# Rounding scratch of the angle tables in PSUM, and 4x4 patches picked by one-hot matmuls, in a one-core vision layer

## The edit

The rounded turns go to PSUM in place of the SBUF scratch, for all three kinds of table. The 4x4 patches are no longer gathered: all 256 of their rows are loaded as they lie, VectorE makes a one-hot table by comparing the indices (loaded to every partition) with the row number, and 32 matmuls pick and turn them in place of 16 transposes. The gathers of the 2x2 patches start when their own indices are there. Some waits are added, since the banks of PSUM are shared.

```diff
+    put("row_no", p[:, None] + P * np.arange(2)[None, :])
...
-        id2 = sb("id2_sb", [P, 2], I32)
+        id2 = sb("id2_sb", [P, 2 * P], I32)
...
         @block.sync
-            sp.dma_start(id2[:, :], t["id2"]).then_inc(idx_in, 16)
-            sp.dma_start(id1[:, :], t["id1"]).then_inc(idx_in, 16)
-            sp.dma_start(id0[:, :], t["id0"]).then_inc(idx_in, 16)
+            sp.dma_start(id1[:, :], t["id1"]).then_inc(id1_in, 16)
+            sp.dma_start(id0[:, :], t["id0"]).then_inc(id0_in, 16)
...
         @block.gpsimd
-            pool.wait_ge(idx_in, 48)
-            for q in range(2):
-                nc.gpsimd.indirect_dma_start(raw2[:, q, :], None, t["px2"], bass.IndirectOffsetOnAxis(
-                    ap=id2[:, q:q + 1].bitcast(U32), axis=0)).then_inc(raw2_in, 16)
+            pool.wait_ge(id1_in, 16)
             for g in range(8):
                 nc.gpsimd.indirect_dma_start(raw1[:, g, :], None, t["px1"], bass.IndirectOffsetOnAxis(
                     ap=id1[:, g:g + 1].bitcast(U32), axis=0)).then_inc(raw1_in, 16)
+            pool.wait_ge(id0_in, 16)
...
         @block.scalar
             act.dma_start(cst[:, :], t["consts"]).then_inc(const_in, 16)
+            act.dma_start(id2[:, :], t["id2"].rearrange("p q -> (p q)").partition_broadcast(P)).then_inc(id2_in, 16)
+            act.dma_start(px2[:, :, :], t["px2"].rearrange("(k p) n -> p k n", p=P)).then_inc(px2_in, 16)
...
         @block.vector
+            def whole_turns(bank, n, m):
+
+                return pf[:, 512 * bank:512 * bank + n * m].rearrange("p (a b) -> p a b", b=m)
...
             dve.wait_ge(const_in, 16)
+            dve.wait_ge(id2_in, 16)
+            own.link(v.tensor_copy(scr_f[:, 0:2 * P], id2[:, :]))
+            own.inc(v.tensor_scalar(pick2[:, 0], scr_f[:, 0:2 * P], C["row_no"][:, 0:1], None, ALU.is_equal))
+            v.tensor_scalar(pick2[:, 1], scr_f[:, 0:2 * P], C["row_no"][:, 1:2], None, ALU.is_equal).then_inc(pick2_ready, 1)
+            own.sync()
             for k, steps in enumerate((1, 1, NT)):
                 turns(trig1[:, k], steps, 3 + k)
             own.sync()
-            fraction(trig1, view(scr_f, 0, [P, 3, D])[0],
-                     frac1_ready, 1)
+            fraction(trig1, whole_turns(4, 3, D), frac1_ready, 1)
...
-                fraction(ytab[:, k], view(scr_f, 0, [P, D, TB])[0], yfrac_ready, k + 1)
+                fraction(ytab[:, k], whole_turns(4, D, TB), yfrac_ready, k + 1)
...
-                fraction(xe[k], view(scr_f, 0, [P, XP, D])[0], xfrac_ready, k + 1)
+                fraction(xe[k], whole_turns(0, XP, D), xfrac_ready, k + 1)
...
+            dve.wait_ge(t2_sb, 1)
             for k in range(TA // XP):
                 part(k)
...
         @block.tensor
-            pe.wait_ge(raw2_in, 32)
+            pe.wait_ge(px2_in, 16)
+            pe.wait_ge(pick2_ready, 1)
             for q in range(2):
                 for b in range(B):
-                    k = (q * B + b) * P
-                    ins = nc.tensor.transpose(pf[0:48, k:k + P], raw2[:, q, b * 48:(b + 1) * 48], ident)
+                    at = (q * B + b) * P
+                    for k in range(2):
+                        ins = mm(pf[0:48, at:at + P], lhsT=px2[:, k, b * 48:(b + 1) * 48], rhs=pick2[:, k].rearrange("p (s q) -> p q s", q=2)[:, q],
+                                 start=k == 0, stop=k == 1)
             ins.then_inc(t2_ps, 1)
...
             pe.wait_ge(byb1_ready, 1)
+            pe.wait_ge(yfrac_ready, 2)
...
             pe.wait_ge(y2_sb, 1)
+            pe.wait_ge(xfrac_ready, 4)
```

More of the change, by code:

```diff
@@ L88 @@
 _WIDTHS = [("ident", P), ("ltri", P), ("iota_s", P), ("iota_b", NBLK), ("off", 6), ("ids", 2 * TILES),
-           ("valid", TILES), ("ew", NE), ("eidx", NE), ("sgn", B * TA), ("cmask", CG), ("regroup", P), ("row0", B), ("half0", B), ("ones", B), ("strips", B)]
+           ("valid", TILES), ("ew", NE), ("eidx", NE), ("sgn", B * TA), ("cmask", CG), ("regroup", P), ("row0", B), ("half0", B), ("ones", B), ("strips", B), ("row_no", 2)]
 COL = {}
@@ L283, in vit_layer @@
         kt_sb, at = view(wroom, at, [P, NG // 4, 2, 16])
+        pick2, at = view(wroom, at, [P, 2, 2 * P])
         assert at <= N_FC
@@ L300, in vit_layer @@
         scr_f, at = view(sroom, at, [P, XP * D])
-        raw2, at = view(sroom, at, [P, 2, B * 48])
+        px2, at = view(sroom, at, [P, 2, B * 48])
         raw1, at = view(sroom, at, [P, 8, B * 12])
@@ L404, in vit_layer @@
         x3_ps = ps[:, 4, 0:3 * P // 2].bitcast(F16)
-        idx_in, ssm_in, const_in, tokw_in = sem("idx_in"), sem("ssm_in"), sem("const_in"), sem("tokw_in")
+        pick2_ready, px2_in, id2_in = sem("pick2_ready"), sem("px2_in"), sem("id2_in")
+        id1_in, id0_in = sem("id1_in"), sem("id0_in")
+        ssm_in, const_in, tokw_in = sem("ssm_in"), sem("const_in"), sem("tokw_in")
         four_in, bound_taken = sem("four_in"), sem("bound_taken")
@@ L416, in vit_layer @@
         xhigh_ready, xlow_ready = sem("xhigh_ready"), sem("xlow_ready")
-        raw2_in, raw1_in = sem("raw2_in"), sem("raw1_in")
+        raw1_in = sem("raw1_in")
         byb1_ready, byb0_ready = sem("byb1_ready"), sem("byb0_ready")
```

## What the kernel has to compute

```python
def _level(x, idx, W, b, p, gp):
    Bsz, C, H, _ = x.shape
    h = H // p
    t = x.reshape(Bsz, C, h, p, h, p).transpose(0, 2, 4, 3, 5, 1).reshape(Bsz, h * h, p * p * C)
    t = t[:, idx]                       # idx is an input: 4096, 1024 or 256 rows
    t = t.reshape(Bsz, h * h // gp, gp * p * p * C)
    return t @ W.T + b
...
outs = [outs[0]] + [_interp_linear(o, n_tokens) for o in outs[1:]]
y = jnp.concatenate(outs, axis=-1) @ Wf.T + bf
...
dA = softplus(log_delta)[:, None] * (A_real + 1j * A_imag)          # 192 x 64
CB = C_mat * (exp(dA) - 1.0) / A * B_mat
K = einsum('dn,dnl->dl', CB, exp(dA[:, :, None] * arange(L))).real  # the filter
y = irfft(rfft(u, 2 * L) * rfft(K, 2 * L), 2 * L)[:, :L]
...
h = concatenate([cls_tok, tokens])
h = h + attn(layernorm(h))
h = h + moe(layernorm(h))               # 8 experts, top 2, gelu, 192 -> 768 -> 192
```

## Where the time went without the edit

| | us |
|---|---|
| median of 3 runs (lowest, highest) | 343.23 (342.81, 344.28) |
| profiled execution | 342.25 |
| its span | 340.4 |
| busy PE, PEld, DVE | 280.4, 214.9, 225.9 |
| busy ACT, POOL | 174.5, 186.7 |
| GpSimd begins its first gather (4x4 patches) | 6.29 |
| ScalarE begins on the second half of the 1x1 patches (L715) | 76.43 |
| TensorE begins to turn them (L1376) | 77.16 |

### Its profile

How to read it: one execution, slowest core, us unless ns; L and a number is a source line. 1 busy time by engine, 2 the same in 40 slices (tenths; PEclk the granted TensorE clock), 3 DMA queues, 4 the chain that set the end, 5 groups by cost and what they waited for, 6 DMA issues and landing times.

```text
span 340.4 us, 7286 instructions
## 1 busy us (share of the span) xinstructions
PE 280.4 (82%) x2432; PEld 214.9 (63%) x2432; DVE 225.9 (66%) x531; ACT 174.5 (51%) x270; POOL 186.7 (55%) x151
## 2 busy tenths in 40 slices
PE   0528739889999999439698999999999999999960
PEld 0418437777455656238376777788888788888740
DVE  4999997346799986799898854555454455444430
ACT  5969992155450467930487844444444444444420
POOL 3788887771201224502547666665766667666331
PEclk9975775999999999955999999999999999999995
DMA  4995550650605140842998223232332323232200
GB/s 124 295 278 203 191 194 10 203 191 1 162 1 164 22 140 2 274 147 66 303 297 230 38 29 59 32 50 43 44 55 35 54 44 43 45 45 28 23 2 0
DMA packets 22816, 35.45 MB, mean 104 GB/s; under 512 B 5350, under 2 KB 16092, under 8 KB 22782
## 3 DMA queue, kind: packets, MB, share of 16 engines
q1 hardware_dynamic: 13406, 26.77, 25.5%
q0 software_dynamic: 9088, 7.65, 14.6%
q10 hardware_dynamic: 288, 0.57, 0.6%
HBM read 29.39 MB, written 7.16 MB: 107 GB/s over the span
## 4 chain that ended last, share of the span: by engine, by line
PE 57%; POOL 17%; DMA 8%; DVE 8%; issue 6%; ACT 1%; POOLq 0%; SPq 0%; DVEq 0%
PE ps L1590 16%; POOL sroom L592 12%; PE ps L1605 10%; PE ps L1613 7%; PE ps L1507 6%; PE ps L1600 5%; PE ps L1466 5%; DMA sroom<-x_rows,idx 4%; POOL sroom L588 4%; DMA out<-sroom,idx 2%; PE ps L1582 2%; DMA id_sb<-id 1%; DVE wroom L1079 1%; PE ps L1571 1%; PE ps L1409 1%
## 5 line engine op out<-in xcount | busy, mean ns | idle before, releaser
L632 POOL DMA_INDIRECT out<-sroom,idx x40 | 64.3, 1607 | 51.8 <-DVE sroom L1289 33.5
L1590 PE MATMUL ps<-wroom,sroom 128*128 x400 | 71.6, 326 | 3.3 <-issue 2.7
L1296 DVE SCALAR_TENSOR_TENSOR sroom<-ps,wsc,sroom 128x768 f16<-128x768 f32 x40 | 40.7, 1017 | 37.5 <-ACT sroom L877 37.5
L623 POOL DMA_INDIRECT sroom<-x_rows,idx x40 | 46.4, 1161 | 29.8 <-DVE idx L1264 17.9
L877 ACT ACTIVATE sroom<-ps,wsc 128x768 f16<-128x768 f32 x40 | 36.0, 901 | 51.0 <-PE ps L1613 51.0
L873 ACT ACTIVATE sroom<-ps,wsc 128x768 f32<-128x768 f32 x40 | 36.1, 902 | 42.6 <-PE ps L1590 42.5
L1590 PEld LDWEIGHTS ps<-wroom,sroom 128*128 128x128 f16 x400 | 38.1, 98 | 26.5 <-issue 5.1
L592 POOL DMA_INDIRECT sroom<-px,id_sb x32 | 42.1, 1317 | 9.8 <-issue 9.8
L1605 PE MATMUL ps<-wroom,sroom 128*128 x480 | 46.5, 247 | 0.2 <-DVE sroom L1296 0.2
L1605 PEld LDWEIGHTS ps<-wroom,sroom 128*128 128x128 f16 x480 | 37.5, 98 | 3.2 <-issue 0.5
L1289 DVE TENSOR_SCALAR sroom<-ps,gate 128x192 f32<-128x192 f32 x40 | 16.7, 417 | 31.6 <-PE ps L1605 30.1
(11 more groups left out here) (271 smaller groups left out, 470.0 us busy)
## 6 DMA issues: line engine op xcount, KB each, us to landing
stage<-w_fc SPq DMA_DIRECT2D x5, 512.0 KB, 7.6
stage<-w_proj SPq DMA_DIRECT2D x5, 512.0 KB, 4.2
stage<-w_proj SPq DMA_DIRECT2D x4, 576.0 KB, 5.6
uroom<-w_fc SPq DMA_DIRECT2D x4, 512.0 KB, 8.7
uroom<-w_proj SPq DMA_DIRECT2D x4, 512.0 KB, 4.2
x_rows<-sroom SPq DMA_DIRECT2D x2, 800.0 KB
sroom<-w_fc SPq DMA_DIRECT2D x4, 384.0 KB, 4.9
sroom<-w_fc SPq DMA_DIRECT2D x8, 192.0 KB, 4.9
```

Of the source, the lines that this page charges most:

```text
L623: nc.gpsimd.indirect_dma_start(xs[:, r, :], None, x_rows, bass.IndirectOffsetOnAxis(ap=idx[:, i:i + 1].bitcast(U32), axis=0), bounds_check ...
L632: nc.gpsimd.indirect_dma_start(out_rows, bass.IndirectOffsetOnAxis(ap=idx[:, i:i + 1].bitcast(U32), axis=0), o_sb[:, i % O_RING, :], None, ...
L1296: v.scalar_tensor_tensor(out=hl[:, par].rearrange("p (k n) -> p k n", k=2), in0=ps[:, 2:4, 0:H // 2], scalar=h_scale, in1=hh[:, par].rearr ...
L1590: ins = mm(ps[:, half, 0:H // 2], lhsT=x3[:, par, x * P:(x + 1) * P], rhs=fc16[:, bass.ds(e * H + (w * N_FC + half * (H // 2)), H // 2)], ...
```

## Timing with the edit

The kernel now needs 1.9% more time.

The changed kernel takes 349.53 us (median of 4, 348.98 to 349.78) against 343.02 us (341.85 to 344.28) for the kernel before, measured together: a ratio of 1.0187, 95% interval 1.0159 to 1.0215. It is slower by 6.5 us. Of the 19 runs of the kernel before that stand beside the experiments further down, one was slow (444.32 us, with a granted clock of 0.65) and enters no ratio.

A forecast was written before the change was run, and what follows sets the result against it. Two chains run until about 77 us, the gathers last by 0.6 us over VectorE's chain through ScalarE and TensorE. That chain's growth, 6.0 minus 0.6 plus 0.2, gives 5.6 us: 348.8 us, between 344.8 and 351.0.

The forecast's parts named there:

- rounding into PSUM: VectorE's angle tables: each large rounding 1.76 us instead of 0.96, six times 0.8 plus 0.3 for the smaller, 5.1 us.
- The gathers had 0.6 us to give: GpSimd's gathers were last by only 0.6 us before TensorE turns the second half, so only that gain is usable.
- The tables: New one-hot tables on VectorE, made before the turns, add about 0.9 us.
- The matmuls that pick the 4x4 patches: On TensorE, they end before VectorE asks for the patches, so no time was added for them.
- the inputs at the start: At the kernel's start, a late index load was to add some 0.2 us.
- how much faster the gathers get: GpSimd: two gathers go, about 2.5 us, others come near 0.94 us each, some 8 us more; end near 64 us.

## Looking back

### Why the prediction was right

It said 348.8 us and the kernel took 349.5, slower by 6.5 us where 5.6 were forecast.

- **The main cause: rounding into PSUM.** The forecast was that the rounding of 128x1536 float32 elements would take 1.76 us into PSUM in place of 0.96 within SBUF, 5.1 us over six large and one small rounding. They took exactly that, 1.76 us each, and 0.76 in place of 0.46 for the small one. This is what made the kernel slower. With the scratch put back in SBUF and all else of the change kept, the kernel took 344.7 us, 4.8 less; with only the scratch moved to PSUM, the kernel before went from 343.4 to 348.1 us, 4.8 more. (By the ratios to the kernel before these are 5.1 and 4.7 us.) The Trainium skill, in "VectorE: DVE Perf Modes", section "Why PSUM operands drop a tier", says that an operand in PSUM costs a float32 instruction its double rate; these rows agree, 1.76 us against 0.96.
- **The gathers had 0.6 us to give.** The forecast said that GpSimd's gathers were last before by 0.6 us only, and that no more of their gain could be used. The chain from VectorE through ScalarE and TensorE ended at 76.56 us, and the gathers let TensorE go on at 77.16. With the two 4x4 gathers left out and the others started sooner, the last gather began 5.3 us earlier, and the kernel took 343.9 us, no less than the 343.4 before. That rules out that the gathers set the end by more; the 0.6 us themselves did not show in its time, as its inputs and its filter product were late in the trace. After the change the last gather begins 15.0 us sooner, at 59.14, and GpSimd idles 22.8 us.
- **The tables.** 0.9 us was forecast for the cast and the two comparisons that make the one-hot table, and they take 0.87. The matmuls that pick the 4x4 patches end at 24.27 us and VectorE takes their result at 28.30, so their 9.8 us cost nothing here, as forecast.
- **Mis-sized: the inputs at the start.** The forecast allowed 0.2 us for indices that land late. VectorE never waits for the indices; it waits for two inputs of the filter, log_delta (0.44 us later than before) and a_imag (0.79 us), which is 1.2 us together. With both new loads issued at 5.00 and 5.38 us and not at 1.64 and 2.12, it waited 0.90 us for c_mat, another input, and began as late. With the rounding moved and nothing else, it began on time, at 12.26 us. The four kernels that were late (the changed one, those with the scratch back in SBUF and with late loads, and the kernel before without its 4x4 gathers) share three things: the rows of the 4x4 patches are loaded directly, the gathers begin 1.7 to 2.1 us sooner, and SyncE issues one load less ahead of a_real and a_imag, which go out 0.5 us sooner. For log_delta the traces point at the direct loads: it was 0.44 to 0.92 us late where they were issued from 1.64 us on, and 0.20 where they came at 5.00. What held a_imag and c_mat stays open.
- **Not forecast: TensorE's clock.** The filter product took 4.47 us in place of 3.92. Before, the granted clock was 0.84 over its last 2.4 us, and after the change 0.72 over its last 2.3. In both, TensorE had worked without a gap on the 6.1 us of projections ahead, at 0.50, which is 1.2 GHz. The four variants have the product longer than the kernel before too, by 0.5 to 1.4 us. Each kernel was traced once, so it may be the trace of the kernel before that is short, and that the change causes the difference is not shown.
- **Mis-sized without consequence: how much faster the gathers get.** Their end was forecast near 64 us and is at 60.5. The forecast left out that they begin 1.8 us sooner (4.47 against 6.29), and had 8 us for faster gathers where 10.0 were measured. It took the gather at 74.14 us as one beside nothing, though VectorE ran norm statistics there; those from 65.38 to 70.38, with VectorE idle, took 0.94 to 0.95 us as well, so the price stands.

The terms as measured give 5.1 + 0.87 + 1.21 + 0.2 + 0.55 = 7.9 us at the small product, where the trace shows 7.93 (76.18 to 84.11). The gathers return 0.67, which leaves 7.26 us when TensorE turns the second half. The profiled executions differ by 6.7 us and the medians by 6.5. The distance is still 7.27 us at 146.90 us (154.17 after), ahead of the loop over the blocks, and 6.75 when GpSimd issues the last output (332.04 and 338.79), so some 0.5 us comes back in that loop.

The forecast had the mechanism, but its number came nearer than its terms: the inputs, the longer turns and the filter product add 1.8 us that it did not have, and the 0.5 us that came back in the loop hid part of that.

### What to carry to other kernels

Before an engine on the chain of work that ended last is relieved, find what would be last next, and by how much: here a chain with GpSimd at 17% of the span hid another that ended 0.6 us earlier. A scratch tile of float32 moved to PSUM takes VectorE's double rate from the single-source instructions that write it (0.96 us became 1.76 here), so it pays only where another engine's wait is worth more than that: here it bought the gathers about 10 us and charged VectorE's chain 5, and only the latter counted. Look at a change's trace at its start too: here the first turns began 1.2 us late by inputs that landed later once other loads and gathers went out early.

### What the runs showed of the hardware

**GpSimd's gathers end when VectorE's rounding within SBUF ends.** In the changed kernel with its scratch back in SBUF, GpSimd's timeline:

```profile
30.33 2.48 POOL L593 DMA_INDIRECT sroom<-px,id_sb  x1 [0.30 <-issue]
33.12 2.48 POOL L593 DMA_INDIRECT sroom<-px,id_sb  x1 [0.30 <-issue]
35.91 2.48 POOL L593 DMA_INDIRECT sroom<-px,id_sb  x1 [0.30 <-issue]
```

They end at 32.81, 35.60 and 38.39 us. VectorE's roundings of the same kernel begin at 31.73, 34.52 and 37.31 and last 0.96, so they end at 32.69, 35.48 and 38.27: each gather ends 0.12 us behind one. Each began 1.40 us before that rounding, beside the subtraction ahead of it, so its 2.48 us are not the rounding's alone. With the rounding in PSUM, gathers beside it took 0.94 us. The Trainium skill, in "SBUF — State Buffer", section "Who interferes with whom", says that such a single-source instruction within SBUF takes a pair of ports that GpSimd needs too, and that whoever comes second is blocked until the other ends; the ends of these gathers agree. VectorE lost little: its large rounding took 0.96 us in five of six places here and 1.01 in the other, and in the kernel before without its 4x4 gathers the small rounding took 0.61 us in place of 0.46, with a gather running from 13.40 to 14.37 us. VectorE's timeline there:

```profile
14.05 0.61 DVE L921 TENSOR_SCALAR sroom<-sroom 128x576 f32<-128x576 f32 x1
```

**Instructions with two sources in SBUF slow most gathers too, but less.** Beside VectorE's table products, from 49 to 61 us in the changed kernel, four of six gathers took 1.36 to 1.49 us and the others 1.90 and 2.41. Beside the subtractions that have one source in PSUM (32.41 to 34.16 us) they took 0.94.

**TensorE's clock did not follow the work one for one.** In their one trace each, the same 96 records of the filter product took 3.92, 4.39, 4.41, 4.45, 4.47 and 5.32 us in six kernels that give TensorE the same projections just ahead of it, at 0.50. In the slowest the granted clock was 0.50 (1.2 GHz) for the first 3.5 us and 0.53 after; in the fastest it was 0.50 for 1.5 us and 0.84 after. Why it rose sooner in one stays open.
